# Alignment stage: the operations that make path cells out of leave columns run on GpSimd in chunks of eight slots, and both walks share one block

## What was changed

The five operations per chunk go to GpSimd, in chunks of eight slots instead of four; only the last chunk (slots 0 to 7) is done by VectorE after the walk. `t1`, `t2` and `t3` get buffers of their own instead of those of the forward walk's flags. The backward walk is in the same block as the forward walk, so each engine goes from one to the other by semaphores. The three stores cover chunks 7 to 13, 2 to 6 and 0 to 1. The semaphores of the first layer are cleared and given free after it.

```diff
-            sems[name] = ctx.enter_context(nc.semaphore(name))
+            sems[name] = nc.alloc_semaphore(name=name)
...
             l0_stage(nc, a, g)
+            nc.clear_and_free_semaphores([h for n, h in sems.items() if n.startswith("l0")])
         dtw_stage(nc, a, g)
...
-        t1, t2, t3 = isq, isn, nu
+        t1, t2, t3 = (sb(n, [32, SLOTS, W], BF16) for n in ("step", "leaves", "entered"))
...
-        STORES = [(13, NCH), (3, 13), (0, 3)]
+        PCH = 8
+        NPC = -(-SLOTS // PCH)
+        STORES = [(7, NPC), (2, 7), (0, 2)]
...
+        def path_span(c):
+            return c * PCH, min((c + 1) * PCH, SLOTS)
...
+            @block.gpsimd
+            def _(pool):
+                for n, c in enumerate(range(NPC - 1, 0, -1)):
+                    lo, hi = path_span(c)
+                    pool.wait_ge(s.I, SLOTS - lo)
+                    nc.gpsimd.tensor_tensor(t2[:, lo:hi], dg[:, lo:hi, 1:W + 1], I[:, lo + 1:hi + 1, 1:W + 1], ALU.mult
+                                            ).then_inc(s.t2, 1)
+                    nc.gpsimd.tensor_tensor(t1[:, lo:hi], I[:, lo:hi, 0:W], I[:, lo:hi, 1:W + 1], ALU.subtract
+                                            ).then_inc(s.t1, 1)
+                    nc.gpsimd.tensor_tensor(t3[:, lo:hi], I[:, lo + 1:hi + 1, 0:W], I[:, lo:hi, 1:W + 1], ALU.subtract
+                                            ).then_inc(s.t3, 1)
+                    pool.wait_ge(s.t1, n + 1)
+                    pool.wait_ge(s.t2, 2 * n + 1)
+                    nc.gpsimd.tensor_tensor(t2[:, lo:hi], t1[:, lo:hi], t2[:, lo:hi], ALU.mult).then_inc(s.t2, 1)
+                    pool.wait_ge(s.t3, n + 1)
+                    pool.wait_ge(s.t2, 2 * n + 2)
+                    nc.gpsimd.tensor_tensor(path[:, lo:hi], t3[:, lo:hi], t2[:, lo:hi], ALU.subtract).then_inc(s.P, 1)
...
+                dve.wait_ge(s.theta, NCH + 1)
+
+                for k, t in enumerate(range(SLOTS - 1, -1, -1)):
+                    if k >= 1:
+                        dve.wait_ge(s.I, k)
+                    nc.vector.tensor_tensor(X[:, t], I[:, t + 1, 0:W], I[:, t + 1, 1:W + 1], ALU.add).then_inc(s.X, 1)
+                    dve.wait_ge(s.X, k + 1)
+                    if k >= LAG:
+                        dve.wait_ge(s.Iedge, k - LAG + 1)
+                    nc.vector.tensor_tensor_scan(I[:, t, W - 1::-1], X[:, t, ::-1], theta[:, t, ::-1],
+                                                 I[:, t, W:W + 1], ALU.add, ALU.is_gt).then_inc(s.I, 1)
+                dve.wait_ge(s.I, SLOTS)
+                n, (lo, hi) = NPC - 1, path_span(0)
+                dve.wait_ge(s.P, n)
...
-        with nc.Block() as block:
-            @block.vector
-            def _(dve):
...
-                    nc.vector.tensor_tensor(X[:, t], I[:, t + 1, 0:W], I[:, t + 1, 1:W + 1], ALU.add).then_inc(s.X, 1)
-                    if c < NCH and t % CH:
-                        (on_path, diagonal_leaves, step_here)[t % CH - 1](c)
...
-                    if c < NCH and t % CH >= 2:
-                        (entered_between, right_diagonal)[t % CH - 2](c)
...
                 for c0, c1 in STORES:
-                    sp.wait_ge(s.P, NCH - c0)
-                    lo, hi = span(c0)[0], span(c1 - 1)[1]
+                    sp.wait_ge(s.P, NPC - c0)
+                    lo, hi = path_span(c0)[0], path_span(c1 - 1)[1]
```

More of the change, by code:

```diff
@@ L571, in _ @@
                     diag_edge(c)
+                for k, t in enumerate(range(SLOTS - 1, LAG - 1, -1)):
+                    act.wait_ge(s.edge, SLOTS - LAG + k + 1)
+                    nc.scalar.activation(I[:, t - LAG, W:W + 1], psI[t % 2][0:32, t:t + 1], ACT.Identity
+                                         ).then_inc(s.Iedge, 1)
             @block.tensor
@@ L596, in _ @@
                     diag_shift(c)
+                pe.wait_ge(s.dge, NCH)
+                for k, t in enumerate(range(SLOTS - 1, LAG - 1, -1)):
+                    pe.wait_ge(s.I, k + 1)
+                    nc.tensor.matmul(psI[t % 2][0:32, t:t + 1], shl[:], I[:, t, 0:1], start=True, stop=True
+                                     ).then_inc(s.edge, 1)
+                for b in range(B):
+                    pe.wait_ge(s.pn, 16 * B)
+                    nc.tensor.matmul(psD[b], g.ctx[:, b], pn[:, b], start=True, stop=True).then_inc(s.ex, 1)
+            @block.gpsimd
[15 more added lines that the diff above has]
+                    nc.gpsimd.tensor_tensor(path[:, lo:hi], t3[:, lo:hi], t2[:, lo:hi], ALU.subtract).then_inc(s.P, 1)
             @block.vector
@@ L685, in _ @@
                 nc.vector.tensor_tensor(theta[:, T:SLOTS], theta[:, T:SLOTS],
-                                        g.C("row_ok")[0:32].unsqueeze(2).broadcast_to([32, SLOTS - T, W]), ALU.mult)
+                                        g.C("row_ok")[0:32].unsqueeze(2).broadcast_to([32, SLOTS - T, W]), ALU.mult
+                                        ).then_inc(s.theta, 1)
+                dve.wait_ge(s.theta, NCH + 1)
[11 more added lines that the diff above has]
+                dve.wait_ge(s.P, n)
+                nc.vector.tensor_tensor(t2[:, lo:hi], dg[:, lo:hi, 1:W + 1], I[:, lo + 1:hi + 1, 1:W + 1], ALU.mult
+                                        ).then_inc(s.t2, 1)
+                nc.vector.tensor_tensor(t1[:, lo:hi], I[:, lo:hi, 0:W], I[:, lo:hi, 1:W + 1], ALU.subtract
+                                        ).then_inc(s.t1, 1)
+                nc.vector.tensor_tensor(t3[:, lo:hi], I[:, lo + 1:hi + 1, 0:W], I[:, lo:hi, 1:W + 1], ALU.subtract
+                                        ).then_inc(s.t3, 1)
+                dve.wait_ge(s.t1, n + 1)
+                dve.wait_ge(s.t2, 2 * n + 1)
+                nc.vector.tensor_tensor(t2[:, lo:hi], t1[:, lo:hi], t2[:, lo:hi], ALU.mult).then_inc(s.t2, 1)
+                dve.wait_ge(s.t3, n + 1)
+                dve.wait_ge(s.t2, 2 * n + 2)
+                nc.vector.tensor_tensor(path[:, lo:hi], t3[:, lo:hi], t2[:, lo:hi], ALU.subtract).then_inc(s.P, 1)
+                for b in range(B):
+                    dve.wait_ge(s.ex, b + 1)
+                    nc.vector.tensor_tensor(g.xT[:, b], g.xT[:, b], psD[b], ALU.add)
             @block.sync
```

## What the kernel has to compute

```python
def _align_one(small, large):            # small: 77 x 128, large: 512 x 128
    D = _pairwise_euclidean(small, large)
    R = _dtw_cost(D)                     # R[i,j] = D[i,j] + min(R[i-1,j], R[i,j-1], R[i-1,j-1])
    i_idx, j_idx, valid = _backtrack(R, T_small, T_large)   # from the last cell back, argmin of diagonal, up, left
    contrib = small[i_idx] * valid[:, None].astype(small.dtype)
    expanded = jnp.zeros((T_large, d), dtype=small.dtype).at[j_idx].add(contrib)
    return expanded
...
x = x + _L0_attn_ref(_layernorm(x, axis=-1), ...)
x = x + _L0_xattn_ref(ctx_1024, _layernorm(x, axis=-1))     # the alignment, vmapped over the batch
x = x + _L0_ffn_ref(...)   # then three more layers
```

## Baseline

| | before |
|---|---|
| time, median of 3 runs (lowest to highest) | 835.15 us (834.63 to 836.3) |
| span of the profiled execution (the page gives no other time of it) | 830.3 us |
| VectorE busy in the span | 620.8 us (75%) |
| GpSimd busy in the span | 81.3 us (10%), x68 |
| backward walk, first add into `X` to the end of the last scan | 388.60 to 452.48 us |
| VectorE busy from 388.40 to 452.60 us | 59.44 of 64.20 us |
| GpSimd busy from 388.40 to 452.60 us | 0.00 us |

### Profiler output for the unedited kernel

How to read it: one execution, slowest core, us unless ns; L and a number is a source line. 1 busy time by engine, 2 the same in 40 slices (tenths; PEclk the granted TensorE clock), 3 DMA queues, 4 the chain that set the end, 5 groups by cost and what they waited for, 6 DMA issues and landing times. The chain is left out here.

```text
span 830.3 us, 9974 instructions
## 1 busy us (share of the span) xinstructions
PE 629.1 (76%) x2711; PEld 381.9 (46%) x2711; DVE 620.8 (75%) x1660; ACT 460.1 (55%) x1084; POOL 81.3 (10%) x68
## 2 busy tenths in 40 slices
PE   4798899899889863443332735899999999999666
PEld 2365555556555522332111311556666666666332
DVE  1687788778778436999997186598889888888257
ACT  3578777787877543443222210556655565565365
POOL 0000000000000000000000000133333333332000
PEclk9799999999999875555555566999999999999899
DMA  5001101001010003000000000000000000001000
GB/s 205 0 2 38 39 0 38 4 34 38 0 39 1 0 12 38 1 1 1 2 11 11 16 1 0 0 1 1 0 0 0 0 0 0 0 2 45 2 2 25
DMA packets 12553, 12.64 MB, mean 15 GB/s; under 512 B 7475, under 2 KB 10701, under 8 KB 12393
## 3 DMA queue, kind: packets, MB, share of 16 engines
q1 hardware_dynamic: 12329, 11.70, 5.0%
q10 hardware_dynamic: 192, 0.58, 0.2%
HBM read 10.23 MB, written 1.98 MB: 15 GB/s over the span
## 5 line engine op out<-in xcount | busy, mean ns | idle before, releaser
L1095 ACT ACTIVATE at_prob<-banks,at_bias 128x512 f32<-128x512 f32 x128 | 86.8, 683 | 92.9 <-DVE at_bias L1180 92.9
L1052 PEld LDWEIGHTS banks<-at_pT,at_vd 128*32 128x32 f32 x1024 | 109.2, 110 | 24.8 <-issue 23.5
L1037 PE MATMUL banks<-at_kc,at_QT 128*128 128x512 f32 x256 | 118.4, 605 | 1.5 <-DVE at_V L1203 1.5
L1052 PE MATMUL banks<-at_pT,at_vd 128*32 128x128 f32 x1024 | 117.8, 273 | 1.0 <-DVE at_pT L1184 1.0
L1139 POOL TENSOR_TENSOR at_kc<-at_kc,at_kl 128x512 f32<-128x512 f32 x32 | 40.5, 1267 | 632.5 <-DVE at_kc L1168 632.5
L1184 DVE STREAM_TRANSPOSE at_pT<-at_prob 128x1024 f32<-128x1024 f32 x64 | 79.3, 1240 | 14.0 <-ACT at_prob L1095 14.0
L1176 DVE TENSOR_REDUCE at_mx<-banks 128x2 f32<-128x1024 f32 x64 | 78.2, 1221 | 4.9 <-PE banks L1037 2.8
L1037 PEld LDWEIGHTS banks<-at_kc,at_QT 128*128 128x128 f32 x256 | 46.0, 189 | 53.7 <-issue 47.9
L334 PE MATMUL banks<-l_x,l_params 128*128 128x512 f32 x128 | 60.6, 618 | 2.8 <-DVE l_x L484 2.8
L341 PE MATMUL banks<-l_h,l_params 128*128 128x256 f32 x256 | 58.9, 383 | 0.0
L593 PE MATMUL banks<-dtw_R,consts 32*32 32x1 f32 x210 | 27.5, 198 | 36.6 <-DVE dtw_R L670 36.4
(11 more groups left out here) (240 smaller groups left out, 1167.4 us busy)
## 6 DMA issues: line engine op xcount, KB each, us to landing
l_params<-in_l SPq DMA_DIRECT2D x8, 774.5 KB, 4.4
params<-in_params SPq DMA_DIRECT2D x1, 1473.5 KB, 11.6
consts<-in_consts ACTq DMA_DIRECT2D x1, 550.0 KB, 4.7
x_rows<-in_x SPq DMA_DIRECT2D x1, 512.0 KB, 5.6
out<-out_rows SPq DMA_DIRECT2D x2, 256.0 KB, 2.5
scratch_heads<-at_oh SPq DMA_DIRECT2D x8, 56.0 KB
at_oT<-scratch_heads SPq DMA_DIRECT2D x1, 448.0 KB
dtw_D<-scratch_dist SPq DMA_DIRECT2D x2, 174.0 KB, 5.2
```

What stands on the lines that cost most here:

```text
L1037: nc.tensor.matmul(psS[p][:, c], QT[:, k % B, q0:q0 + P], kc[:, k % BODY], start=True, stop=True).then_inc(s.S, 1)
L1052: m = nc.tensor.matmul(psO[k % 2][0:G4 * DH, 0:P], vd[:, k % 2, r], pT[:, k % 2, :, r * Q32:(r + 1) * Q32], start=(r == 0), stop=(r == NR ...
L1095: nc.scalar.activation(prob[:, p, c], psS[p][:, c], ACT.Exp, bias=bias[:, p, c:c + 1], scale=float(SCALE), accum_out=sums[:, bass.ds(col, ...
```

## On the chip

Slower: a run takes 1.4% more time than it did.

The changed kernel takes 846.67 us (median; 839.1 to 847.12) against 834.89 us of the kernel before: ratio 1.0138, 95% interval 1.0089 to 1.0187, so it is slower by 0.9 to 1.9%. The forecast had the direction right, but said 862 us; the measured step is +12 us where +27 were forecast.

The account below looks back on a forecast made before the run. VectorE's own add and scan chain bounds the backward walk; 835 - 9 (extras removed) + 36 (holds) + 1 (top chunk) + 1 (last chunk, store) = 864 us, some holds in gaps, so 862; 80% range 838 to 878.

Parts of the forecast that it names:

- What is removed: Backward walk: the five extra VectorE operations cost 0.33 us per chunk of four, for 26 chunks about 9 us.
- GpSimd keeps up: Backward walk: a GpSimd chunk takes 3.2 us, less than eight bare steps of VectorE (4.1 us).
- Add and scan are held by GpSimd: Backward walk: VectorE's add and scan wait until a GpSimd operation is done, about 0.6 us for each of 60 operations.
- 60 operations of 0.6 us add 36 us: Backward walk: if add and scan are held, 60 GpSimd operations add about 0.6 us each, 36 us.
- the 2 us: Two added terms: 1 us for the smaller top chunk, an estimated 1 us for the larger last chunk and store.
- the tail's 1 us: Behind the backward walk: the larger last chunk and store add an estimated 1 us.

## Looking back

### Why the prediction had the direction right and the size wrong

- **The main cause of the outcome.** Moving the five path operations to GpSimd made the kernel slower by 12 us (834.89 to 846.67 us) because GpSimd's reads hold VectorE's add and scan, the chain that bounds the backward walk. The holds cost 19.8 us where the move saved 9.4, so the walk went from 63.9 to 74.3 us, which is 10.4 of the 12 us. With the GpSimd operations replaced by memsets, which only write, the walk was 54.5 us; with the add's result in PSUM, which leaves the scan one SBUF tensor operand, no scan was stretched and the walk was 62.8 us.
- **What is removed, forecast 9 us: right.** With the five operations left out altogether the walk was 54.5 us, 9.4 less than before, and the kernel took 821.29 us.
- **GpSimd keeps up: right.** GpSimd was done with a chunk of eight slots 2.44 us before the next could begin, and the stretch behind the walk grew by 0.2 us where 1 was forecast.
- **Add and scan are held by GpSimd: right.** The forecast took it from an operation of two columns in the attention layer, which ended just after the GpSimd operation under which it began. The longest scan was 644 ns under GpSimd operations that read and 277 ns under memsets. For this form the Trainium skill ("SBUF — State Buffer", Who interferes with whom) says that a VectorE instruction with two SBUF inputs contends with a GpSimd instruction that reads SBUF, and not with one that only writes it. The runs agree on both halves.
- **The step that failed: 60 operations of 0.6 us add 36 us.** This term was mis-sized. The walk with the operations on GpSimd is 74.3 - 54.5 = 19.8 us longer than without them, 0.30 us for each of the 65; in a full chunk of eight slots it is 0.33 us an operation (four steps under its five operations took 3.68 us, the four behind them 2.02), against the 0.6 forecast. The forecast charged each hold with the whole length of the GpSimd operation, as if the held instruction then still had all of its own time to run. In fact it ends within 0.1 us of GpSimd's end, so in the records its own time lies inside the hold: the first GpSimd operations of a chunk start 0.57 us apart, one add or scan (0.25 us on average) gets through in that time, and 0.32 us are lost. Whether the held instruction works while it waits, or GpSimd's reading ends ahead of its record and lets it run in full, the records do not tell; the price is the same. The same count gives 0.11 and 0.75 us for operations of half and twice the columns; with chunks of four and of sixteen slots the walk (67.1 and 76.5 us) lost 0.10 and 0.73. With 0.32 us the forecast's own sum would have been 835 - 9 + 60 x 0.32 + 2 = 847 us. That this meets the measured 846.67 is in part luck: of the 2 us, the tail's 1 us measured 0.2, and about 1 us of the measured slowdown lies outside the walk.
- **The row for it was at hand.** In the kernel before, the operation of 0.23 us that was held began at 605.82 us, 0.27 us before GpSimd's end at 606.09, and ended at 606.12. Had it waited and then run in full, it would have ended at 606.32. A second pair in the same trace says so more plainly:

```profile
539.02 1.27 POOL L1142 TENSOR_TENSOR at_vd<-at_V,consts 128x512 f32<-128x512 f32 x1
539.15 1.17 DVE L1180 TENSOR_SCALAR at_bias<-at_mb,params 128x2 f32<-128x2 f32 x1
...
603.66 0.23 DVE L1180 TENSOR_SCALAR at_bias<-at_mb,params 128x2 f32<-128x2 f32 x1
```

  An operation that takes 0.23 us alone (603.66) began 0.13 us behind GpSimd, took 1.17 us, and ended at 540.32, 0.03 us after GpSimd's 540.29.
- **What the walk does not explain.** The medians differ by 11.8 us, the walk and its tail by 10.6, which leaves 1.2 us. The profiled executions differ by more, 14.4 us in span, and the other 3.8 us lie in three later stretches that run almost the same instructions at a lower granted clock of TensorE (0.83, 0.86 and 0.90 instead of 0.91, 0.90 and 0.96). But the profiled execution of the kernel before was a quick one: timed executions with a span on record took 1.7 to 2.0 us more than their span, so its 830.3 us are about 832 us of time, an estimate, some 2.6 under its median. One execution of the changed kernel took 839.1 us; in which stretch it was shorter no profile shows. Why the clock was granted otherwise was not tried.

### What to carry to other kernels

Before work is moved from VectorE to an idle GpSimd, look at what VectorE does meanwhile: beside a latency chain of two-operand SBUF instructions, each GpSimd operation that reads SBUF cost here about its own length less one VectorE instruction: 65 operations cost 19.8 us to save 9.4. Three ways to lessen that were measured, by the walk: fill instructions of VectorE left between the steps (the kernel before, 63.9 us of walk), shorter GpSimd operations (67.1 instead of 74.3 us), or one operand of the chain in PSUM (62.8 us). In time, four-slot chunks came out level with the kernel before (ratio 1.0006) and the operand in PSUM 0.02 to 0.6% faster. When a hold is read from a trace, price it by the end of the held instruction, not by the length of the one that holds it.

### What the runs showed of the hardware

- The held VectorE instruction's own time is, in the records, hidden in the hold: add and scan ended 0.02 to 0.1 us after the GpSimd operation, for operations of 0.34 to 1.18 us alike, although they take 0.16 and 0.27 us alone.
- Two SBUF tensor inputs are not the only form that is held: the held operations of the attention layer (0.23 us alone, 1.17 us under GpSimd) have one such input and a column of scalars. The runs here changed add and scan alone, so what else makes a form wait is open.
- GpSimd hardly waited longer for two-operand scans than for others: its first operation of a chunk took 605 ns in the median beside the two-operand scans (607 at most) and 612 ns where the scan had one SBUF tensor operand; only the last one, which starts under a scan already running, took longer beside the two-operand scans, 692 against 657 ns. No run has these operations with VectorE idle, so the whole of GpSimd's wait is not shown.
- On 32 partitions in bf16 a GpSimd operation took 0.39, 0.60 and 1.03 us for 128, 256 and 512 columns, so (1.03 - 0.39) / 384 = 1.7 ns a column, and about 0.18 us whatever its size.
- A step with the add's output in PSUM and read from there takes 0.53 us, against 0.51 through SBUF: that is 0.02 us a step for a scan that GpSimd no longer holds.
